# Second attention of a four-layer kernel: ScalarE's and VectorE's other orders as a turn opens, value products taken two key blocks at a time

### What does this kernel compute?

```python
h = rms_norm(x, norm_weight)
q, k, v = (split_heads(t) for t in jnp.split(h @ w_qkv.T, 3, axis=-1))
q = apply_rope(q)
k = apply_rope(k)
k = jnp.concatenate([pm, k], axis=2)
v = jnp.concatenate([pm, v], axis=2)
scores = jnp.einsum('bhid,bhjd->bhij', q, k) * scale
scores = jnp.where(causal, scores, jnp.finfo(scores.dtype).min)
attn = jax.nn.softmax(scores, axis=-1)
out = jnp.einsum('bhij,bhjd->bhid', attn, v)
return out.transpose(0, 2, 1, 3).reshape(b, n, heads * dim_head) @ w_out.T
```

### What does the change do?

ScalarE's list no longer begins with two operand copies ahead of block 0: all eight copies stand one block later or more. The second reciprocal of a turn is split: its logarithm stays at the turn's end, its exponential goes behind block 0's exponentials of the next turn. VectorE takes the first low part, and the normalisation and output addition of the pair before, one block later; at block 12 it takes the maximum ahead of the add. TensorE takes the value products of two key blocks together at every other step, and those of block 11 ahead of the second transpose of the maxima.

```diff
-    LOW_AT = {0: 0, 6: 1}
+    LOW_AT = {1: 0, 6: 1}
     QK_AT = {1: 0, 2: 1}
-    TURN_AT = (10, 13)
-
-    SUMS_AT, NORM_AT, OUT_AT = 7, (9, 0), (11, 2)
-    STACKS_AT = {-1: [(0, 0), (0, 1)], 0: [(1, 1)], 1: [(0, 2)], 2: [(1, 0)], 3: [(1, 2)], 4: [(0, 3)], 5: [(1, 3)]}
+
+    PV_AT = {2: (0,), 4: (1, 2), 6: (3, 4), 8: (5, 6), 10: (7, 8), 12: (9, 10), 13: (11,)}
+    TURN_AT, LAST_MAX_AT = (10, 13), 12
+
+    SUMS_AT, NORM_AT, OUT_AT = 7, (9, 1), (11, 3)
+    STACKS_AT = {0: [(0, 0)], 1: [(0, 1)], 2: [(1, 1), (0, 2)], 3: [(1, 0)], 4: [(1, 2)], 5: [(0, 3)], 6: [(1, 3)]}
...
# TensorE
-                    if n is not None and m in TURN_AT:
-                        max_turn(n, TURN_AT.index(m))
-                    for h in range(2):
-                        if before is not None and m >= 2:
-                            pv(before, 1 - p, h, m - 2, uses[m - 2, h])
+                    if n is not None and m == TURN_AT[0]:
+                        max_turn(n, 0)
+                    if before is not None:
+                        for b in PV_AT.get(m, ()):
+                            for h in range(2):
+                                pv(before, 1 - p, h, b, uses[b, h])
+                    if n is not None and m == TURN_AT[1]:
+                        max_turn(n, 1)
...
# ScalarE
-            def reciprocals(n, c):
-
+            def logarithms(n, c):
                 use, r = st.next()
                 act.wait_ge(st_full, use + 1)
                 wait_if(act, oT_done, n * 2 + c - 1)
                 nc.scalar.activation(rec[c][:], stp[r][:], ACT.Ln).then_inc(st_free, 1)
+                return use
+
+            def reciprocals(c, use):
+
                 act.wait_ge(st_free, use + 1)
                 nc.scalar.activation(rec[c][:], rec[c][:], ACT.Exp, scale=-1.0).then_inc(rec_done, 1)
...
             def body(n, p, before, ahead):
-                for m in range(-1, NB):
-                    if before is not None and m >= 0:
+                for m in range(NB):
+                    if before is not None:
                         for h in range(2):
-                            exps(before, h, m)
+                            use = exps(before, h, m)
+                    if m == 0 and second(before) is not None:
+
+                        reciprocals(1, use)
                     if before is not None and m == SUMS_AT:
-                        reciprocals(before, 0)
+                        reciprocals(0, logarithms(before, 0))
...
                 if before is not None:
-                    reciprocals(before, 1)
+                    use = logarithms(before, 1)
+                if n is None:
+                    reciprocals(1, use)
...
# VectorE
-                        if m >= 2:
+                        if m >= 2 and m != LAST_MAX_AT:
                             add(before, m - 2, uses)
...
                         for h, u in SCORES_AT.get(m, ()):
                             maxima(n, p, h, u)
+                    if before is not None and m == LAST_MAX_AT:
+                        add(before, m - 2, uses)
```

### What does the profiler show before the change?

The page is one execution under the profiler, slowest core; times in us unless marked ns, Lnnn a source line. Parts: engine busy times, 40 slices in busy tenths (PEclk is TensorE's granted clock), DMA queues, the critical chain, the costliest instruction groups (busy, mean ns, idle before and its releaser), DMA issues. The chain is left out here.

```text
span 3056.5 us, 47850 instructions
## 1 busy us (share of the span) xinstructions
PE 2664.6 (87%) x14848; PEld 1499.0 (49%) x14848; DVE 2142.3 (70%) x3946; ACT 1628.9 (53%) x2716; POOL 387.3 (13%) x511
## 2 busy tenths in 40 slices
PE   4888888887765899999999999999999988999998
PEld 2111111114543455555555555555555547888888
DVE  6999999996666877777778778778777652322222
ACT  2899999995211444544544544445445434444443
POOL 0000000002332221121221211211212100000000
PEclk7899999999888899999999999999999988999999
DMA  5311111100000000000000000000000010000000
GB/s 158 79 32 32 31 31 31 31 0 2 7 8 22 31 18 19 10 19 19 10 19 19 10 19 19 10 19 10 19 19 10 10 45 19 8 4 5 5 4 8
DMA packets 37992, 66.49 MB, mean 22 GB/s; under 512 B 4957, under 2 KB 22502, under 8 KB 37386
## 3 DMA queue, kind: packets, MB, share of 16 engines
q1 hardware_dynamic: 37898, 65.24, 7.5%
HBM read 37.70 MB, written 10.49 MB: 16 GB/s over the span
## 5 line engine op out<-in xcount | busy, mean ns | idle before, releaser
L357 DVE TENSOR_REDUCE s_neg_max<-s_scores 128x1 f32<-128x1024 f32 x512 | 597.5, 1214 | 35.5 <-PE s_scores L298 28.5
L382 ACT ACTIVATE s_exps<-s_scores,s_neg_max 128x1024 f32<-128x1024 f32 x512 | 568.8, 1113 | 58.6 <-DVE s_neg_max L357 54.7
L1189 ACT ACTIVATE s_exps<-s_scoresT 128x512 f32<-128x512 f32 (+3 forms) x640 | 285.3, 471 | 418.1 <-PE s_scoresT L1080 162.5
L1268 DVE TENSOR_REDUCE s_max<-s_scores 128x1 f32<-128x132 f32 (+7 forms) x512 | 373.5, 755 | 78.7 <-PE s_scores L1050 59.2
L1076 PE MATMUL s_scoresT<-s_q,s_kHH 128*128 128x512 f32 (+3 forms) x768 | 342.6, 446 | 68.4 <-ACT s_exp_sum L1189 67.2
L298 PE MATMUL s_scores<-s_q_stack,s_k_stack 96*128 96x512 bf16 x1024 | 314.1, 393 | 86.2 <-ACT s_exps L382 49.6
L1309 DVE TENSOR_TENSOR s_exp_sum<-s_exp_sum,s_exps 128x512 f32<-128x512 f32 (+4 forms) x768 | 322.4, 463 | 9.4 <-PE s_outT L1097 7.4
L1552 ACT ACTIVATE s_hT<-s_ps_h,s_b 128x512 f32<-128x512 f32 x288 | 192.9, 688 | 226.3 <-PE s_ps_h L1485 225.3
L1076 PEld LDWEIGHTS s_scoresT<-s_q,s_kHH 128*128 128x128 f32 x768 | 151.4, 197 | 308.9 <-issue 146.3
L312 PE MATMUL s_post_acc<-s_exps,s_v_scaled 128*32 128x512 f32 x2048 | 276.0, 612 | 22.5 <-ACT post L372 21.8
L1097 PE MATMUL s_outT<-s_exps,s_v 128*64 128x512 f32 (+3 forms) x1280 | 291.0, 490 | 0.0
(11 more groups left out here) (196 smaller groups left out, 4065.0 us busy)
## 6 DMA issues: line engine op xcount, KB each, us to landing
s_h_batch<-hT SPq DMA_DIRECT2D x32, 512.0 KB, 3.3
s_q_stack<-q_parts SPq DMA_DIRECT2D x48, 192.0 KB
s_k_stack<-k_parts SPq DMA_DIRECT2D x48, 192.0 KB
s_w<-qkv_wT SPq DMA_DIRECT2D x32, 192.0 KB, 2.4
k_parts<-s_qk_parts SPq DMA_DIRECT2D x40, 128.0 KB, 2.4
q_parts<-s_qk_parts SPq DMA_DIRECT2D x24, 128.0 KB, 2.4
s_w<-w1T SPq DMA_DIRECT2D x1, 2304.0 KB, 8.8
s_w<-w2T SPq DMA_DIRECT2D x1, 2304.0 KB
```

Source lines behind the costliest of these rows:

```text
L357: nc.vector.tensor_reduce(nm[:, u % RING, h:h + 1], ps[n % RING][:], AX, ALU.max, negate=True).then_inc(max_ready, 1)
L382: nc.scalar.activation(e[:, u % RING, h, :], ps[n % RING][:], ACT.Exp, bias=nm[:, u % RING, h:h + 1], accum_out=den[:, u % RING, h:h + 1]) ...
L1189: nc.scalar.activation(out[:, 0:n_q], stp[r][:, 0:n_q], ACT.Exp, scale=SCALE).then_inc(st_free, 1)
L1268: last = nc.vector.tensor_reduce(dst, src, AX, ALU.max)
```

### What were the times without the change?

| | |
|---|---|
| time, median of 3 runs (lowest to highest) | 3061.53 us (3049.29 to 3068.11) |
| profiled execution: time, span | 3058.29 us, 3056.5 us |
| mean granted TensorE clock | 0.948 |
| PE busy | 2664.6 us (87%) |
| DVE busy | 2142.3 us (70%) |
| ACT busy | 1628.9 us (53%) |
| POOL busy | 387.3 us (13%) |

### What was predicted before the run?

TensorE was taken to bind the second attention, so only its idle gaps could be won: 3061 - 101 (two gaps) - 10 (clock) + 31 (new waits) = 2981; predicted 2980 us, range 2945 to 3030.

### Did it help?

The edit cost 1.0% of the run time.

The changed kernel took 3093.82 us (median of 4 runs, 3088.22 to 3097.99), the one before 3062.57 us in the same comparison: ratio 1.010, 95% interval 1.0078 to 1.0123. It is 1% slower, where 2.7% faster was forecast. The profiled execution took 3088.22 us, its span is 3086.4 us and the mean granted clock 0.930, against 0.948 before.

What follows compares the result with a forecast made beforehand.

Steps and rivals of the forecast that it cites:

- TensorE binds: Second attention, middle slices: TensorE busy nine tenths of the time, so only its idle gaps can be won.
- two gaps of 2.23 and 1.0 us a turn: TensorE's waits for ScalarE's first exponentials and, near turn's close, the last maximum; together 3.2 us a turn, 101 us won.
- New waits cost 1 us a turn: Allowance of 31 us for odd blocks without value product, the late third copy, and the output product at block 3.
- ScalarE's third operand copy ends shortly before the scores need it: Third copy now ends shortly before head 0's first scores need it; one reason for the 31 us of new waits.
- Up to 20 us of clock is won, 10 taken: Slow-clock stretch behind a TensorE gap, 4 us at granted 0.57, may go too: up to 20 us, 10 in the sum.
- The strongest way to the other side: Odd blocks wait 0.8 us for ScalarE's exponentials, five times a turn; about 3090 us; slower by over 1% given 0.07.

### Why was the prediction wrong?

The main cause of the measured outcome is a meeting of VectorE and GpSimd. The new order brings VectorE's two adds of key block 1, which read both inputs from SBUF, under two GpSimd instructions of 2.4 us. They took 1.48 and 2.72 us where the two together took 1.02 before, and TensorE, waiting for VectorE to empty a score buffer, stood idle for 3.0 us in each of some 30 turns. Behind that gap its clock fell in most turns: a window of 4 us shows a granted 0.50, the lower level of 1.2 GHz. With the adds moved behind the maxima and everything else of the change kept, the kernel took 2928.55 us in place of 3093.82; with GpSimd's product by the sine cut to 4 columns 2957.19 us, while the same cut in the kernel before changed nothing (3060.63 us against 3060.85).

Point by point:

- *TensorE binds and two gaps of 2.23 and 1.0 us a turn can be won.* Right. Both waits are gone from the trace of the changed kernel, and with VectorE's maxima out ahead of the held adds the time fell by 132 us from the kernel before, more than the 101 us of the two gaps.
- *New waits cost 1 us a turn.* This is the step that failed. The prediction named the place, block 3, "where VectorE has little slack", and then took 31 us for it without a row behind the number. The new waits were 3.6 us a turn (77.5, 6.4 and 6.0 us over some 25 turns), more than the two that went (3.2 us). What was missing is that the adds may take longer: nothing in the sum stands for it, though the profile before showed a GpSimd product ending 0.4 us ahead of them. The change moved GpSimd's work 2.3 us later in the turn and the adds 1.8 us earlier. The direction of both shifts can be read from the diff, and 0.4 us is little room.
- *ScalarE's third operand copy ends shortly before the scores need it.* No wait of TensorE on a copy is among those of the changed kernel.
- *Up to 20 us of clock is won, 10 taken.* Wrong in sign, and what there was to win was more. A turn that lasts 45.4 us at full clock lasts 47.8 us with the slow stretch. The kernel before has turns of 45.5 us at full clock too, and its mean turn is 46.6 us (27 turns from 1124.8 to 2382.3 us by VectorE's copies of the values); after the change it is 47.6 us (27 turns from 1136.2 to 2420.1 us). So at full clock the change was worth nothing, as one gap took the place of two, and the 31 us of loss are nearly all clock: about 2.2 us a turn in place of 1.1. This split is read from turns of equal work, no run isolated it. With the adds moved, the clock stays at 1.00 in these turns and one lasts 42.4 us: the two gaps and the 1.1 us of clock make 135 us over 31 turns, and 132 came.
- *The strongest way to the other side: each odd block waits for the exponentials, 3090 us.* The time came out there by luck, in another way (and five times 0.8 us over 31 turns, less the 101 won, give 3084 us). TensorE's waits on exponentials in these scores are 1.9 us in the whole execution. Taking the value products singly again gave 3083.05 us, 11 less: the 3.0 us wait was 2.0 us there, and it was a wait for VectorE, not for the exponentials.

The Trainium skill, page "SBUF — State Buffer", section "Who interferes with whom", states that a VectorE instruction with two SBUF inputs contends with a GpSimd instruction that reads SBUF; by the section "SBUF: two separate sides" of the same page of the Trainium skill whichever starts first gets the shared ports for the whole instruction, and the other is blocked. The trace agrees: each held add ended 0.42 us behind GpSimd's instruction, and multiplications with one input in PSUM kept their 1.22 us. By these sentences the adds could have been priced at the remainder of the GpSimd instruction that they meet.

### What carries over to other kernels?

When a change shifts one engine's list against another's, look for what will now run side by side, and not only for who waits on whom: for each VectorE instruction with two SBUF inputs, ask what GpSimd does at that moment, before and after. Where such a meeting can't be avoided, put the instructions that free another engine's buffers ahead of the one that may be held; here that alone turned 1.0% slower into 4.3% faster. Price a gap of TensorE by the clock behind it too: here the slow stretch cost 2.4 us behind a gap of 3.0.

### What did the runs show of the hardware?

- A held instruction shows as a long one, not as idle time: VectorE's busy time rose by 82 us with no instruction more, and among VectorE's waits in the second attention none is for GpSimd. Two adds in a row can each meet a GpSimd instruction of their own: GpSimd's next one began while the first add was still in progress, and was itself 0.12 us longer (2.49 in place of 2.37 us).
- The granted clock fell behind gaps of 2.0, 2.2 and 3.0 us, in most turns but not in all, and stayed at 1.00 where the gap was 0.8 us. The kernel with the gap at 2.0 us (value products taken singly) took 11 us less than the changed one, the kernel with the gap at 0.8 us (GpSimd's product cut) 137 us less.
